# Experts sorted by their rows on the chip, a fixed size for each rank, written out in a row

## The chip, the cores and the metric

The kernel runs on one core of one Trainium2 chip. The time is device time in microseconds (us) of one execution; the median of three runs counts.

## What is computed

A block with gated cross-attention and a gated mixture of experts, on 4 x 512 rows of 512 numbers:

```python
x = x + tanh(g_xattn) * attention(layernorm(x), ctx)      # keys and queries from ctx, softmax over 512
h = layernorm(x)                                          # 2048 rows
scores = softmax(h @ wg_router.T)                         # 32 experts
w, idx = top_k(scores, 6); w = w / sum(w)                 # six experts a row
xe[e] = the rows of h that chose expert e                 # at most 768
g, u = xe @ w_gate[e], xe @ w_up[e]                       # 512 -> 352
ye = (silu(g) * u) @ w_down[e]                            # 352 -> 512
y = sum over the six of w * ye
x = x + tanh(g_ffn) * (y + silu(h @ ws_gate) * (h @ ws_up) @ ws_down)
```

Six choices of 2048 rows are 12,288 rows for 32 experts, 384 on average. Which expert gets how many is known on the chip alone, behind the router. Results are wanted to near float32, so every product of two matrices is made of three matmuls (`product`, lines 1582 to 1586): each operand is held as a rounded high part and a low part, and high x high, high x low and low x high are added up.

## The kernel before

All engines have their own list of instructions, written out by hand, and wait for each other by semaphores. The first part, to about 314 us, is attention, router and the shared network in four rounds, with the last round's shared network (six blocks, `shared_gate_up`) beside the ranking of the rows. In it VectorE's `place` turns the counts that TensorE's `rank_rows` made into a block number and a place for each row and expert, and stores each expert's row count (`rows_i`) and the largest of them (`most_i`). `table_values` and TensorE's `fill_table` make of it, for each expert, a list of row numbers; `finish_tables` writes these lists for two experts at a time.

Then come the 32 experts, number 0 to 31. Their rows go in blocks of 128: three full ones, and a fourth of 64, so that up to 448 rows fit (`MAIN`). For each expert

- SyncE loads the weights to `raw` (`load_raw`), ScalarE writes their high parts and VectorE their low parts (`e_full`, `e_pair`, `e_rest`, `e_down`), one expert ahead;
- POOL gathers the rows from memory, by the list, to four tiles `eg`, two experts ahead, all four blocks of every expert (`gather`);
- TensorE turns each tile in four 128-wide transposes (`turn_e`, line 1851), ScalarE and VectorE write the high and the low part of the result side by side to `eT`, so that the rows of an expert become the columns of its matmuls;
- TensorE makes gate and up from the weights and `eT`, in four groups: two with 24 matmuls each (`gate_up_T`), one of 8 (`gate_up_rest`) and one of 12 (`gate_up_pair`), 68 in all, each on as many columns as the expert has rows; ScalarE and VectorE make silu(g) * u in `eh` and its two parts in `ehT`;
- TensorE multiplies by the down weights, nine matmuls on 512 columns for a full block and six for the block of 64 (`down_T`);
- ScalarE scales the result to `ys`, and POOL adds it to the output in memory by an indirect transfer (`scatter`).

TensorE's order within expert e is: first gate/up group of e, tables for e+3, turns of blocks 0 and 1 of e+1, second group, turns of blocks 2 and 3 of e+1, third and fourth group, down. VectorE's (`dve_expert`) follows it: `make_eh(0)`, low parts of the turns, `h_lo(0)`, low part of the gate weights, in every second expert `finish_tables`, `make_eh(1)`, low parts of blocks 2 and 3, `h_lo(1)`, which the down matmuls wait for, and so on.

An expert has two versions of its code, one for 448 columns and four blocks (`four`), one for 384 and three (`three`); TensorE, VectorE, ScalarE and POOL each load the row count to a register and branch (`rest_of_expert`, line 365). Where there is no fourth block, its semaphores are passed on (`pass_event`, and on POOL a transfer of one number, `pass_transfer`, line 607). Experts 0 and 1 and 28 to 31 are written out; 2 to 27 are a loop of two experts (`main_experts`). A slow path for experts of over 448 rows stands behind it and isn't run.

## Time and profile before

| | |
|---|---|
| median of 3 runs | 1040.39 us (1039.71 to 1043.23) |
| the profiled execution | 1041.64 us |
| its span, first to last instruction | 1039.9 us |
| TensorE matmul busy | 1014.6 us, 98% |
| VectorE / ScalarE / POOL busy | 712.1 / 556.0 / 450.2 us |
| first expert's first matmul, last expert's last | 314.43 and 1030.30 us |

PE is TensorE, PEld its weight loads, DVE VectorE, ACT ScalarE, SP SyncE; a q behind it means the engine's sequencer, which fetches and branches. In a timeline the first number is a start, the second a length, and in brackets stands how long the engine was idle before and what ended it. Matmuls overlap: one lasts longer than the step from its start to the next one's, and the step is what it costs. PEclk is the granted TensorE clock as a share of 2.4 GHz.

### The profile page before, as it was taken

The numbers are of one execution on the slowest core, as the hardware profiler recorded it, in microseconds if no ns is written. First come the engines' busy times: TensorE is split into PE (matmuls) and PEld (weight loads), VectorE is DVE, ScalarE is ACT, GpSimd is POOL, SyncE is SP. The second block draws the span as 40 slices with busy tenths as digits, with TensorE's granted clock in tenths as the row PEclk, the third lists the DMA queues.
The fourth block names the chain that finished last, engine by engine and source line by source line (L and its number), as shares of the span: only waits on it lengthen the run. The fifth ranks groups of instructions, "written<-read, shape, count | busy, mean of one in ns | idle before, by whom it ended". The sixth has DMA issues, their size and how long they took to land. (4 is left out here: it accounts for less than half of the span.)

```text
span 1039.9 us, 17956 instructions
## 1 busy us (share of the span) xinstructions
PE 1014.6 (98%) x5630; PEld 890.8 (86%) x5634; DVE 712.1 (68%) x1406; ACT 556.0 (53%) x1030; POOL 450.2 (43%) x424
## 2 busy tenths in 40 slices
PE   7899999999999989999999999999999999999996
PEld 4688788788888879999989999888998889998985
DVE  5767457356787775777777777776777777777651
ACT  5763354442235554566655655565656655656652
POOL 2202002001032654666456665556566556665523
PEclk9999999999999998999999999999999999999999
DMA  8201200101225875787777877777788767787735
GB/s 307 105 1 41 102 1 31 52 1 71 94 82 179 219 172 135 181 181 198 181 189 188 176 184 184 184 187 182 169 181 212 168 166 206 169 178 189 197 87 68
DMA packets 84403, 150.70 MB, mean 145 GB/s; under 512 B 8288, under 2 KB 43360, under 8 KB 84352
## 3 DMA queue, kind: packets, MB, share of 16 engines
q0 software_dynamic: 26000, 61.23, 30.3%
q1 hardware_dynamic: 57776, 87.77, 26.3%
q10 hardware_dynamic: 576, 1.05, 0.3%
q8 instruction: 29, 0.48, 0.2%
q14 instruction: 22, 0.18, 0.1%
HBM read 113.71 MB, written 36.31 MB: 144 GB/s over the span
## 5 line engine op out<-in xcount | busy, mean ns | idle before, releaser
L591 POOL DMA_INDIRECT out<-ys,add_idx x115 | 257.1, 2236 | 208.9 <-ACT ys L938 183.3
L1584 PE MATMUL bank<-eT,e_full 128*128 128x448 f32 (+1 forms) x512 | 184.8, 361 | 4.8 <-issue 4.8
L1586 PE MATMUL bank<-eT,e_full 128*128 128x448 f32 (+1 forms) x512 | 181.9, 355 | 0.0
L1585 PE MATMUL bank<-eT,e_full 128*128 128x448 f32 (+1 forms) x512 | 181.7, 355 | 0.0
L582 POOL DMA_INDIRECT eg<-xn_rows,idx x128 | 135.2, 1056 | 67.2 <-issue 28.6
L1585 PE MATMUL bank<-e_down,ehT 128*128 128x512 f32 (+1 forms) x288 | 112.9, 392 | 0.0
L1584 PE MATMUL bank<-e_down,ehT 128*128 128x512 f32 (+1 forms) x288 | 112.5, 391 | 0.0
L1586 PE MATMUL bank<-e_down,ehT 128*128 128x512 f32 (+1 forms) x288 | 112.5, 391 | 0.0
L951 ACT ACTIVATE eh<-bank 128x448 f32<-128x448 f32 (+1 forms) x64 | 33.5, 523 | 145.2 <-PE bank L1586 145.2
L1584 PEld LDWEIGHTS bank<-eT,e_full 128*128 128x128 f32 x512 | 97.1, 190 | 10.5 <-issue 5.3
L1585 PEld LDWEIGHTS bank<-eT,e_full 128*128 128x128 f32 x512 | 97.3, 190 | 5.1
L1586 PEld LDWEIGHTS bank<-eT,e_full 128*128 128x128 f32 x512 | 97.0, 189 | 4.5
L1498 DVE TENSOR_TENSOR eh<-bank,eh 128x448 f32<-128x448 f32 (+1 forms) x64 | 38.1, 596 | 90.0 <-ACT eh L951 90.0
L552 POOL TENSOR_SCALAR ve<-mv 128x1 f32<-128x1 f32 (+1 forms) x20 | 5.2, 262 | 208.3 <-DVE mv L1168 196.3
L938 ACT ACTIVATE ys<-bank,w_tab 128x512 f32<-128x512 f32 x96 | 63.9, 688 | 52.8 <-PE bank L1586 52.8
L1085 DVE TENSOR_TENSOR e_full<-raw,e_full 128x1024 fp32r<-128x1024 f32 x64 | 78.3, 1223 | 17.4 <-ACT e_rest L707 17.4
L1339 DVE TENSOR_TENSOR eT<-bank,eT 128x512 fp32r<-128x512 f32 (+1 forms) x128 | 73.7, 617 | 8.0 <-ACT eT L921 7.6
L1292 DVE TENSOR_TENSOR onehot<-iota_s,pos 128x2048 bf16<-128x2048 bf16 x32 | 73.0, 2280 | 0.0
L971 ACT ACTIVATE ehT<-eh 128x448 fp32r<-128x448 f32 (+3 forms) x96 | 53.6, 558 | 32.4 <-DVE eh L1512 23.8
L921 ACT ACTIVATE eT<-bank 128x512 fp32r<-128x512 f32 (+1 forms) x128 | 62.6, 543 | 15.0 <-PE bank L1851 14.1
L1584 PE MATMUL bank<-xnT,gu_hi 128*128 128x512 f32 x176 | 69.9, 397 | 0.0
L1586 PE MATMUL bank<-xnT,gu_lo 128*128 128x512 f32 x176 | 68.7, 390 | 0.0
(228 smaller groups left out, 2273.9 us busy)
## 6 DMA issues: line engine op xcount, KB each, us to landing
raw<-in_L_ffn_w_gate SPq DMA_DIRECT2D x32, 704.0 KB, 5.7
raw<-in_L_ffn_w_up SPq DMA_DIRECT2D x32, 704.0 KB, 4.4
raw<-in_L_ffn_w_down SPq DMA_DIRECT2D x32, 512.0 KB, 4.4
raw<-in_L_ffn_w_down SPq DMA_DIRECT2D x32, 192.0 KB, 4.7
out<-x_sb SPq DMA_DIRECT2D x16, 256.0 KB, 2.0
xn_rows<-xn SPq DMA_DIRECT2D x14, 256.0 KB, 2.0
x_sb<-in_x SPq DMA_DIRECT2D x3, 1024.0 KB, 10.0
ctx_sb<-in_ctx SPq DMA_DIRECT2D x4, 512.0 KB, 4.4
```

The lines of the kernel that those rows point to most:

```text
L582: pool.indirect_dma_start(out=S["eg"][j][:], out_offset=None, in_=xn_dram, in_offset=bass.IndirectOffsetOnAxis(ap=idx_of(q, j), axis=0)).t ...
L591: pool.indirect_dma_start(out=out_rows, in_=ys[j][0:rows, :], in_offset=None, out_offset=bass.IndirectOffsetOnAxis(ap=add_of(q, j)[0:rows, ...
L921: act.activation(eT[q][0][:, :, j * P:j * P + n], src[:, :, 0:n], ACT.Copy).then_inc(eT_hi, 1)
L938: act.activation(ys[j][:], bank[Y_BANK[j]][:], ACT.Copy, scale=column).then_inc(y_scaled, 1)
L971: act.activation(S["ehT"][0:m, t, 0:n], S["eh"][t][0:m, 0:n], ACT.Copy).then_inc(e_hi, 1)
L1085: dve.tensor_tensor(e_full[slot][1][:, :, cols], raw[p][:, :, 0:F2], e_full[slot][0][:, :, cols], ALU.subtract)
L1292: dve.tensor_tensor(S["onehot"][par][:], s_all, pos_e, ALU.is_equal)
L1339: dve.tensor_tensor(eT[q][1][:, :, cols], src[:, :, 0:n], eT[q][0][:, :, cols], ALU.subtract).then_inc(eT_lo, 1)
L1498: dve.tensor_tensor(eh, bank[GU_BANK[t][1]][:, 0:n], eh, ALU.mult).then_inc(e_h, 1)
L1584: pe.matmul(ps, lhs[0], rhs[0], start=start, stop=False)
L1585: pe.matmul(ps, lhs[0], rhs[1], start=False, stop=False)
L1586: return pe.matmul(ps, lhs[1], rhs[0], start=False, stop=stop)
```

## The change

Every expert gets a rank by its row count, largest first, on the chip: VectorE makes a key of count x 32 + number, takes the eight largest four times over, and keeps the expert's number of each key (`order_experts`). A table in the program (`ROWS`) gives each rank a fixed number of rows, from 448 down to 360; the first 19 (`HALVED`) have a fourth block. The rank's number replaces the expert's number everywhere; SyncE (weights) and VectorE (`table_values`) load the expert of a rank to a register (`expert_at`). There are no branches on the row count and no loop: all 32 experts are written out, and each has its matmuls, its steps on VectorE and ScalarE and its scatters on its rank's rows. Where an expert has more rows than its rank's size, the slow path runs, now with four blocks for each expert.

The fourth blocks of two experts are gathered together, 64 rows each, to one tile, and turned together (`turn_halves`); ScalarE and VectorE write one half to the first expert's `eT` and the other to a side tile, and one expert later copy it to the second's. So 10 turns serve the 19 fourth blocks. `finish_tables` writes a list for it (`halves_tab`).

```diff
+    ROWS = ([448] * 2 + [440] * 2 + [432] + [424] * 2 + [416] * 2 + [408] * 3 + [400] * 4 + [392] * 3 + [384] * 5
+            + [376] * 2 + [368] * 3 + [360] * 3)
+    LEAST = 2
+    REST = NBLK - LEAST
+    HALVED = sum(rows > FULL * P for rows in ROWS)
+    blocks_of = lambda e: BLK if ROWS[e] > FULL * P else FULL
+    blocks_to = lambda e: FULL * e + min(e, HALVED)
+    rows_of = lambda e, j: min(P, ROWS[e] - j * P)
...
+        def rows_left(eng):
             eng.wait_ge(most_ready, 1)
-            return eng.value_load(S["most_i"][0:1, 0:1], min_val=0, max_val=T)
-        def rest_of_expert(eng, e, four, three):
-            with eng.If(eng.value_load(S["rows_i"][0:1, bass.ds(e, 1)], min_val=0, max_val=T) > FULL * P):
-                four()
-            with eng.Else():
-                three()
-        def pass_event(eng, event, before, n=1):
-            eng.wait_ge(event, before)
-            eng.sem_inc(event, n)
-        def main_experts(eng, expert):
-            expert(0, 0, 2, 0)
-            expert(1, 1, 2, 0)
-            with eng.Fori(1, E // 2 - 2) as i:
-                expert(2 * i, 0, 2, i)
-                expert(2 * i + 1, 1, 2, i)
-            for e in range(E - 4, E):
+            return eng.value_load(S["most_i"][0:1, 0:1], min_val=0, max_val=E * (T + 1)) > 0
+        def expert_at(eng, k):
+            return eng.value_load(S["order"][0:1, bass.ds(k, 1)], min_val=0, max_val=E - 1)
+        def main_experts(expert):
+            for e in range(E):
                 expert(e, e % 2, min(2, E - 1 - e), e // 2)
...
             sp.wait_ge(attend_done, NT)
+            sp.wait_ge(order_ready, 1)
+            sp.nop(nofuse=True)
+            expert = expert_at(sp, 0)
             for p in range(3):
-                load_raw(0, p)
+                load_raw(0, p, expert)
+            expert = expert_at(sp, 1)
             for lt in range(3):
                 store_shared(B - 1, lt)
-            load_raw(1, GATE)
-            load_raw(1, UP)
+            load_raw(1, GATE, expert)
+            load_raw(1, UP, expert)
             store_shared(B - 1, 3)
-            load_raw(1, DOWN)
-            with sp.Fori(2, E) as e:
+            load_raw(1, DOWN, expert)
+            for e in range(2, E):
+                expert = expert_at(sp, e)
                 for p in range(3):
-                    load_raw(e, p)
-            with sp.If(most_rows(sp) > MAIN):
+                    load_raw(e, p, expert)
...
+            def gather_halves(i):
+                pool.tensor_copy(S["halves_at"][:], S["halves_tab"][:, bass.ds(i, 1)]).then_inc(halves_idx, 1)
+                pool.wait_ge(halves_idx, i + 1)
+                pool.nop(nofuse=True)
+                pool.indirect_dma_start(out=S["eg"][FULL][:], out_offset=None, in_=xn_dram,
+                                        in_offset=bass.IndirectOffsetOnAxis(ap=S["halves_at"][:], axis=0)
+                                        ).then_inc(eg_in[FULL], 16)
...
-            def pass_transfer(event):
-                pool.nop(nofuse=True)
-                pool.dma_start(S["unused"][0:1, 0:1], xn_dram[T:T + 1, 0:1]).then_inc(event, 16)
...
-                    for j in range(BLK):
-                        pool.wait_ge(eT_psum, BLK * (e + 1) + j + 1)
+                    for j in range(FULL):
+                        pool.wait_ge(eT_psum, FULL * (e + 1) + j + 1)
                         gather(e + 2, q, j)
-                def four():
-                    experts_before_added(e)
-                    for j in range(BLK):
-                        scatter(e, q, j)
-                def three():
-                    experts_before_added(e)
-                    for j in range(FULL):
-                        scatter(e, q, j)
-                    pass_transfer(added[FULL])
-                rest_of_expert(pool, e, four, three)
+                    if q == 0 and e + 2 < HALVED:
+                        pool.wait_ge(halves_psum, i + 1)
+                        gather_halves(i + 1)
+                experts_before_added(e)
+                for j in range(blocks_of(e)):
+                    scatter(e, q, j)
...
+            def halves_hi_part(e, i):
+                act.wait_ge(halves_psum, i + 1)
+                src = bank[e0_bank(e, FULL)][:].rearrange("p (c t) -> p c t", t=P)
+                act.activation(eT[0][0][:, :, FULL * P:MAIN], src[:, :, 0:HALF], ACT.Copy).then_inc(eT_hi, 1)
+                act.activation(S["side"][0][:], src[:, :, HALF:P], ACT.Copy).then_inc(side_hi, 1)
+            def side_hi_part(i):
+                act.wait_ge(side_hi, i + 1)
+                act.activation(eT[1][0][:, :, FULL * P:MAIN], S["side"][0][:].bitcast(F32), ACT.Copy).then_inc(eT_hi, 1)
...
-                link(dve.tensor_reduce(S["most"][:], bank[1][:, 0:E], AX, ALU.max))
-                dve.tensor_copy(S["rows_i"][:], bank[1][:, 0:E])
-                dve.tensor_copy(S["most_i"][:], S["most"][:]).then_inc(most_ready, 1)
...
+            def order_experts():
+                dve.wait_ge(ranked, 1)
+                for q in range(2):
+                    dve.wait_ge(xn_stored[q], 16 * (1 + NT // 2))
+                dve.wait_ge(iota_done, 11 + len(set(ROWS)))
+                key, keys = S["key"], S["keys"]
+                link(dve.scalar_tensor_tensor(key[:], bank[1][:, 0:E], float(E), iota_e[:], ALU.mult, ALU.add))
+                for k in range(0, E, 8):
+                    dve.nop(nofuse=True)
+                    link(dve.max(keys[:, k:k + 8], key[:]))
+                    if k + 8 < E:
+                        link(dve.scalar_tensor_tensor(key[:], key[:], keys[:, k + 7:k + 8], key[:], ALU.is_lt, ALU.mult))
+                link(dve.tensor_copy(S["keys_i"][:], keys[:]))
+                dve.tensor_scalar(S["order"][:], S["keys_i"][:], E - 1, None, ALU.bitwise_and).then_inc(order_ready, 1)
+                link(dve.tensor_tensor(S["over"][:], keys[:], most_key[:], ALU.subtract))
+                link(dve.tensor_reduce(S["most"][:], S["over"][:], AX, ALU.max))
+                dve.tensor_scalar(S["most_i"][:], S["most"][:], 0.0, None, ALU.max).then_inc(most_ready, 1)
+                dve.wait_ge(order_ready, 1)
...
+                expert = expert_at(dve, e)
...
+                for n in range(2):
+                    dve.tensor_scalar(S["halves_tab"][n * HALF:(n + 1) * HALF, bass.ds(i, 1)],
+                                      S["t2"][0:HALF, n, FULL:FULL + 1], zero_row[0:HALF, 0:1], None, ALU.add)
...
+            def halves_lo_part(e, i):
+                dve.wait_ge(eT_hi, blocks_to(e) + BLK)
+                dve.wait_ge(side_hi, i + 1)
+                src = bank[e0_bank(e, FULL)][:].rearrange("p (c t) -> p c t", t=P)
+                cols = slice(FULL * P, MAIN)
+                dve.tensor_tensor(eT[0][1][:, :, cols], src[:, :, 0:HALF], eT[0][0][:, :, cols], ALU.subtract
                                   ).then_inc(eT_lo, 1)
+                dve.tensor_tensor(S["side"][1][:], src[:, :, HALF:P], S["side"][0][:], ALU.subtract
+                                  ).then_inc(side_lo, 1)
+            def side_lo_part(e, i):
+                dve.wait_ge(side_lo, i + 1)
+                dve.tensor_copy(eT[1][1][:, :, FULL * P:MAIN], S["side"][1][:].bitcast(F32)).then_inc(eT_lo, 1)
...
+            order_experts()
             place()
...
-                        eT_lo_part(e + 1, 1 - q, 3)
+                        if q and e + 1 < HALVED:
+                            halves_lo_part(e + 1, i + 1)
+                        elif e + 1 < HALVED:
+                            side_lo_part(e + 1, i)
...
-                def four():
-                    body(MAIN)
+                body(ROWS[e])
+                if e < HALVED:
                     dve.wait_ge(half_copied, e + 1)
                     dve.tensor_tensor(half_sum[0:HALF, :], bank[Y_BANK[FULL]][0:HALF, :], half_lo[0:HALF, :], ALU.add
                                       ).then_inc(half_added, 1)
-                def three():
-                    body(FULL * P)
-                    pass_event(dve, half_added, e)
-                rest_of_expert(dve, e, four, three)
...
+            def turn_halves(e, i):
+                pe.wait_ge(eg_in[FULL], 16 * (i + 1))
+                pe.wait_ge(eT_lo, blocks_to(e) + 1 if e else 2)
+                for c in range(KD):
+                    ins = pe.transpose(bank[e0_bank(e, FULL)][:, c * P:(c + 1) * P],
+                                       S["eg"][FULL][:, c * P:(c + 1) * P], ident[:])
+                ins.then_inc(halves_psum, 1)
...
-                        turn_e(e + 1, 3)
+                        if q and e + 1 < HALVED:
+                            turn_halves(e + 1, i + 1)
...
-                        pe.wait_ge(eT_lo, BLK * (e + 1) + BLK)
+                        pe.wait_ge(eT_lo, blocks_to(e + 2))
+                        if q and e + 1 < HALVED:
+                            pe.wait_ge(side_lo, i + 2)
...
-                def four():
-                    body(MAIN, BLK)
-                def three():
-                    body(FULL * P, FULL)
-                rest_of_expert(pe, e, four, three)
-            main_experts(pe, pe_expert)
-            with pe.If(most_rows(pe) > MAIN):
+                body(ROWS[e], blocks_of(e))
```

On TensorE, between the second and the third gate/up group, an expert of the loop had this (`eg` is the gathered tile, `e_rest` the third group's weights; REGISTER_ALU and ISA are register work):

```order
L1586 MATMUL bank<-eT_0,e_full_1 128x448
L1844 REGISTER_ALU
L1851 MATMUL bank<-ident,eg 128x128 x4
L1849 ISA
L1851 MATMUL bank<-ident,eg 128x128 x4
L1893 REGISTER_ALU
L1896 MATMUL bank<-eT_0,e_rest 128x448
```

The fifth expert now has this, one group of turns and 432 columns:

```order
L1641 MATMUL bank<-eT_1,e_full_0 128x432
L1642 MATMUL bank<-eT_0,e_full_1 128x432
L1905 MATMUL bank<-ident,eg 128x128 x4
L1958 MATMUL bank<-eT_0,e_rest 128x432
L1958 MATMUL bank<-eT_1,e_rest 128x432
```

The turn of the fourth block and the register work are gone there.

On TensorE, from the last down matmul of one expert to the first of the next, in the loop:

```order
L1586 MATMUL bank<-e_down_0,ehT 128x512
L367 UNCONDITIONAL_BRANCH
L379 UNCONDITIONAL_BRANCH
L379 ISA
L365 TENSOR_LOAD rows_i
L365 ISA x2
L365 COMPARE_AND_BRANCH
L1878 REGISTER_ALU
L1879 ISA
L1881 ISA
L1584 MATMUL bank<-eT_0,e_full_0 128x448
```

and now, at the same place between two experts of 384 rows:

```order
L1640 MATMUL bank<-e_down_0,ehT 128x512
L1641 MATMUL bank<-e_down_1,ehT 128x512
L1642 MATMUL bank<-e_down_0,ehT 128x512
L1640 MATMUL bank<-eT_0,e_full_0 128x384
L1641 MATMUL bank<-eT_1,e_full_0 128x384
```

The load of the row count and the branches have left TensorE's list.

On VectorE, behind the ranking, the end of `place` and the shared network's next step stood so (`pos` is a row's place in its block, `silu` the shared network's tile):

```order
L1275 CAST pos<-rank_i 128x512 [waits route]
L1276 TENSOR_REDUCE most<-bank 128x1 [waits route]
L1277 CAST rows_i<-bank 128x32 [waits route]
L1278 CAST most_i<-most 128x1
L1239 TENSOR_TENSOR silu<-bank,silu 128x512 [waits silu_done]
```

Now the sort stands ahead of `place`; this is its end, behind the key and three more pairs of a MAX and a comparison:

```order
L1302 MAX keys<-key 128x8 [waits route]
L1305 CAST keys_i<-keys 128x32 [waits route]
L1306 TENSOR_SCALAR order<-keys_i 128x32 [waits route]
L1307 TENSOR_TENSOR over<-keys,most_key 128x32
L1308 TENSOR_REDUCE most<-over 128x1 [waits route]
L1309 TENSOR_SCALAR most_i<-most 128x1 [waits route]
L1282 SCALAR_TENSOR_TENSOR rank<-bank,others_from 128x512 [waits xn_stored0,xn_stored1,ranked,order_ready]
```

Three instructions left the end of `place`, and thirteen came ahead of it.

## Rows read from the trace of the kernel before

**Rows 1.** Stretches: us, each engine busy (x instructions), PEclk, DMA share, GB/s.
```profile
413.69:946.12 532.43, 532.43 (x3133) 483.30 (x3132) 399.38 (x754) 314.45 (x580) 317.75 (x240) 1.00 0.76 184
```

**Rows 2.** Stretches of one expert each; columns as in rows 1.
```profile
338.40:361.95 23.55, 23.55 (x134) 20.98 (x133) 16.57 (x29) 13.90 (x26) 14.63 (x13) 1.00 0.80 202
457.51:477.78 20.27, 20.27 (x128) 18.96 (x127) 15.60 (x34) 12.15 (x24) 12.94 (x10) 1.00 0.78 194
521.64:545.19 23.55, 23.55 (x134) 20.98 (x133) 17.97 (x31) 12.96 (x25) 13.65 (x10) 1.00 0.75 186
390.50:413.69 23.19, 23.19 (x127) 21.89 (x128) 11.45 (x20) 11.05 (x22) 8.44 (x9) 0.87 0.55 119
```

**Rows 3.** Timeline, TensorE: start us, us, engine line op out<-in.
```profile
471.08 0.33 PE L1584 MATMUL bank<-eT,e_pair 128*128 128x384 f32 x1
471.25 0.33 PE L1585 MATMUL bank<-eT,e_pair 128*128 128x384 f32 x1
...
471.60 0.39 PE L1584 MATMUL bank<-e_down,ehT 128*128 128x512 f32 x1
...
477.78 0.37 PE L1584 MATMUL bank<-eT,e_full 128*128 128x448 f32 x1
```

**Rows 4.** Groups by form: count | busy us, mean ns | idle before.
```profile
L1584 PE MATMUL bank<-eT,e_full 128*128 128x448 f32 x304 | 112.7, 371 | 0.0
```

**Rows 5.** Timeline, TensorE, with idle time before and what ended it.
```profile
385.27 0.39 PE L1922 MATMUL bank<-e_down,ehT 96*128 96x512 f32 x1
390.50 0.68 PE L1584 MATMUL bank<-eT,e_full 128*128 128x384 f32 x1 [4.84 <-issue]
```

**Rows 6.** Line 365: ns min/median/max, first and last start.
```profile
L365 PEldq COMPARE_BRANCH  x51: 65/169/4318, 311.3 to 1009.4; - x51
...
L365 DVEq TENSOR_LOAD <-rows_i x32: 300/305/549, 318.3 to 1013.8; - x32
```

**Rows 7.** Timeline, TensorE, two groups of turns.
```profile
532.73 1.03 PE L1851 MATMUL bank<-ident,eg 128*128 128x128 f32 x8
533.52 1.87 PE L1896 MATMUL bank<-eT,e_rest 128*128 128x448 f32 x8
```

**Rows 8.** Timeline, VectorE, from the router's logits to the first expert's weights.
```profile
253.00 0.19 DVE L1199 TENSOR_TENSOR logit<-bank,logit_lo 128x32 f32<-128x32 f32 x1
253.29 0.20 DVE L1180 MAX8 top<-logit 128x8 f32<-128x32 f32 x1
253.59 0.09 DVE L1184 MATCH_VALUE_LOAD top_at<-top,logit 128x8 f32 x1
...
276.92 0.19 DVE L1276 TENSOR_REDUCE most<-bank 128x1 f32<-128x32 f32 x1
...
278.00 0.69 DVE L1239 TENSOR_TENSOR silu<-bank,silu 128x512 f32<-128x512 f32 x1 [0.60 <-ACT silu L788]
...
286.98 0.69 DVE L1239 TENSOR_TENSOR silu<-bank,silu 128x512 f32<-128x512 f32 x1
...
300.86 1.23 DVE L1085 TENSOR_TENSOR e_full<-raw,e_full 128x1024 fp32r<-128x1024 f32 x1 [0.77 <-ACT e_rest L707]
```

**Rows 9.** Timeline, TensorE, fifth block of the shared network.
```profile
288.05 0.39 PE L1584 MATMUL bank<-xnT,gu_hi 128*128 128x512 f32 x1
```

**Rows 10.** Timeline, VectorE, an expert with table steps.
```profile
462.50 0.56 DVE L1498 TENSOR_TENSOR eh<-bank,eh 128x384 f32<-128x384 f32 x1 [1.32 <-ACT eh L951]
...
470.30 0.58 DVE L1519 TENSOR_TENSOR ehT<-eh,ehT 128x384 fp32r<-128x384 f32 x1
```

**Rows 11.** DMA queues, 0 to 314.43 and 946.12 to 1030.3 us: packets, MB, share.
```profile
q8 instruction: 12, 0.20, 0.3%
...
q8 instruction: 8, 0.13, 0.7%
```

**Rows 12.** DMA issues: KB each, median us from issue to landing.
```profile
raw<-in_L_ffn_w_gate SPq DMA_DIRECT2D x32, 704.0 KB, 5.7
...
out<-ys,add_idx POOLq DMA_INDIRECT x115, 5.2
```

194 lines of the change are left out of this document (105 added, 89 removed).

## Prediction

> **What bounds the kernel now.** I read the stretches first, the expert stage then expert by expert, and last the two ends of that stage. From 413.69 to 946.12 us TensorE is busy in all of the 532.43 us at a granted clock of 1.00 (the 2.4 GHz level), while VectorE has 399.38 us and the other two less [rows 1]. Busy alone proves little, since matmuls overlap; the steps do. One matmul on 384 columns follows the other after 0.17 us, a down matmul after 0.23 us, and the next expert's first matmul follows the last down matmul without a gap [rows 3]. An expert of 384 rows takes 20.27 us, one of 448 rows 23.55 us, the same when written out straight (338.40 to 361.95) as inside the loop (521.64 to 545.19) [rows 2]. So in this stage TensorE's own list of work is the time, and register work and branches cost it nothing, with one exception: at 385.27 us the last down matmul is issued, 390.50 us the next one, 4.84 us of idle that ends by "issue" [rows 5], and one compare-and-branch of TensorE's sequencer lasted 4318 ns where the median is 169 [rows 6]. The expert after it took 23.19 in place of 20.27 us at a mean granted clock of 0.87 [rows 2]: part of it at the 1.2 GHz level, after TensorE had stood still.
>
> **Fewer columns.** 304 matmuls of one kind on 448 columns, 16 an expert, mean 19 experts of 448 and 13 of 384 [rows 4], 13,504 columns in all. The new table adds up to 12,744: 760 fewer. The price of a column is the difference of the two experts: 23.55 - 20.27 = 3.28 us, of which six more down matmuls are 6 x 0.229 (27 take 471.60 to 477.78 us, [rows 3]) = 1.37. The rest, 1.91 us over 64 columns, is 29.8 ns a column, for all 68 matmuls that read it. 760 x 29.8 ns = **22.7 us less**. It lies on the engine that sets the time and nothing hides it. Upper end: no fixed part in a step, so 0.173 us (three steps from 471.08 to 471.60, [rows 3]) over 384 columns, times 68: 30.6 ns a column, 23.3. Lower end: the 2.4 GHz level alone, 0.417 ns x 68 = 28.3 ns, 21.5; and 18.6 if sizes under 384, 136 of the 760 columns, buy nothing. I take 22.7, which two kinds of expert in this very stage show.
>
> **Fewer turns.** Before, each expert's rows are turned in four groups of four 128-wide matmuls; now three, and one group for every two experts of more than 384 rows: 96 + 10 in place of 128, 22 fewer. Eight take from 532.73 to 533.52 us [rows 7], so four take 0.40, or 0.44 if the last of the eight is the short one. 22 x 0.42 = **9.2 us less** (8.7 to 9.6).
>
> **No branches.** The 5.22 us from 385.27 to 390.50 fall back to one step of 0.23, so 5.0 less, and the slow clock behind it, 23.19 - 20.27 = 2.9: **7.9 us less**. The other branches cost TensorE nothing today, so nothing more is gained.
>
> **A longer start.** Sorting puts thirteen instructions on VectorE ahead of the ranks, and takes three away. A MAX8 and what follows it start 0.30 us apart, and what leads to one starts 0.29 ahead [rows 8]; four and four of these are 2.36 us. The other five, at 0.2 like the reduction of 0.19 [rows 8], are 1.0: together 3.4 us. The three that go stood between 276.92 and 278.00, where VectorE then waited for ScalarE anyway [rows 8], so the next step begins 3.4 - 1.1 = 2.3 us later. Then the first expert number is loaded into a register, behind a wait; such a load takes up to 549 ns [rows 6], with its register work about 0.7. The product that this delays ended at 286.98 + 0.69 = 287.67, and TensorE's next block of the shared network began at 288.05 [rows 8, 9]: 0.38 us of slack. TensorE then waits 2.3 + 0.7 - 0.4 = **2.6 us more** (1.5 if the load hides behind the step before, 4 if the second one shows too). Nothing gives that back, since TensorE has no idle time behind it. SyncE now loads the first expert's weights behind the sort, near 276 us. VectorE first uses them at 300.86 us [rows 8], so I cost that at nothing: the shared network's work covers it. Without the cover it would be the 5.7 us that such a load takes to land [rows 12].
>
> **Other engines.** The turn for two experts gives ScalarE and VectorE three short steps for two in a pair of experts, with smaller tiles elsewhere. SyncE and VectorE now load one register an expert where four engines did. POOL loses 22 gathers and 13 dummy transfers; nobody waited for either. These I cost at nothing, because TensorE has no wait in this stage that they could shorten. The nearest wait that could grow is VectorE's in every second expert, which also builds tables: the low part is written 470.30 + 0.58 = 470.88 us and TensorE's down matmuls start at 471.60 [rows 3, 10], 0.7 us of slack. There VectorE gets two tiny table instructions more and one step on 64 columns less, about even. TensorE comes to its down matmuls 0.4 us earlier for the turn that is gone, and at 360 rows 0.7 for 24 columns, of which VectorE's start moves along by a third: the slack falls to between 0.3 and -0.2. At worst 0.5 us over the stage. The tail loses one tiny transfer behind the last scatter, worth as much. I set the two against each other.
>
> **Sum.** 1041.64 (profiled execution, 1.7 around a span of 1039.9) - 22.7 - 9.2 - 7.9 + 2.6 = 1004.4; the median of the runs, 1040.39, is 1.25 lower than that execution, so **1003 us**.
>
> **Rivals.**
> *VectorE becomes the bound.* If its register load and added table steps stand open in each second expert, 14 experts lose the 0.75 us (0.55 of load [rows 6], 0.2 of register work) that the used-up slack no longer covers, some 10 us: 1013. For it: slack of 0.7 [rows 3, 10]. Against: VectorE waits for ScalarE once more at 462.50 us, 1.32 us [rows 10], behind the place of the load. Chance 0.10.
>
> *The clock falls at the start.* A wait of 2.6 us could send TensorE to the 1.2 GHz level as the 4.84 us did [rows 5]: 2.9 more, 1006. Chance 0.08.
>
> *Columns stop counting.* If the weight load set the step below 384 columns, 136 columns buy nothing, 4.1 us: 1007. Against: turns, which load weights too, follow each other at 0.10 us [rows 7], under the 0.16 that 360 columns need. Chance 0.05. The Trainium skill (TensorE: Matmul & The Clock Gate, Back-to-back issue gap) goes further and gives sustained steps of 81 ns at 128 columns and 131 ns at 512. By it a column would be worth 0.13 ns a matmul, an estimate of 6.7 us for the change, and the time 1019. This trace differs: 0.17 us at 384 columns [rows 3], so I give that none of the chance.
>
> *Straight code can't be supplied, and it is slower.* The loop's code is fetched once: from 413.69 to 946.12 us no code packet moves. Now all 32 experts' code is. TensorE stands for 5.0 + 2.9 = 7.9 us whenever code is late, so from five such waits on the gain of 37 is gone; ten give 1082. The last four experts, written out, moved 8 packets of the larger code queue, so 64 or so are to come. Against: those 8, and the 12 before the experts [rows 11], stopped TensorE nowhere; the one wait was at a jump. Chance 0.03, and 0.04 for one to four waits (1011 to 1035). The Trainium skill (Runtime: NRT & Kernel Launch, Instruction fetch mechanics) says code is fetched ahead in order and mostly hidden, and a taken branch to code not loaded waits. By that rule this rival has no case; both stretches above agree.
>
> *The fixed sizes don't hold.* If a sorted expert exceeds its size, the slow path runs 32 x 4 rounds, each of which waits for its scatter, 5.2 us [rows 12]: at least 666 us more, 1670. The table must fit the router's counts; 19 sizes over 384 do match the trace [rows 4]. Chance 0.02.
>
> **How the numbers follow.** The forecast has 0.68. Its lower end: columns 23.3, turns 9.6, start 1.5, and 1 us of the tail, 1000; the runs of before reach 0.7 under their median, so 999. Its upper end: columns 21.5, turns 8.7, start 4 and 0.5 of VectorE, 1007. The clock, the column floor and VectorE reach to 1013, and one code wait or two of the small ones together to 1014. I take 999 to 1014, which leaves out some 0.12. 0.3% of this kernel is 3 us and about what a measurement can tell; faster by more has 0.94 (all but many code waits and the slow path), no change 0.02, slower 0.04.
>
> **What would show it.** In the trace after, an expert takes 23.5 us at 448 rows and about 19.1 at 360, falling 0.24 for each 8 rows; 424 turning matmuls in place of 512; no idle of some 5 us ended by "issue"; one TensorE wait of 2 to 3 us on VectorE between 288 and 292 us; the first expert starts near 317. The prediction is wrong if an expert's time doesn't follow its columns, if TensorE waits for VectorE ahead of down matmuls or for code, or if the experts of one size differ by more than 0.5 us without a turn between them.

## The result and the profile after

The changed kernel takes 1015.8 us (median of 4 runs, 1014.56 to 1016.03), the kernel before 1040.9 us (4 runs): a ratio of 0.9754, 95% interval 0.9742 to 0.9765. It is 25.1 us faster; the forecast was 37, and 1015.8 lies above its range. The profiled execution took 1015.64 us against the 1004.4 us of the sum.

Those 11.2 us stand in three places. The first expert starts at 319.10 us, 4.7 later than before; 2.6 were forecast. From there to the last down matmul it is 681.56 us; 715.87 before, less columns, turns and branches as forecast, is 676.07. Behind that matmul come 13.1 us, 9.6 before. So 2.1 + 5.5 + 3.5 us are missing, and 0.1 around the span. The 1.25 us that were taken off for the median weren't there: this execution lies at the median.

From the page of the changed kernel, the busy time of each engine (share of the span, instructions):

```profile
span 1013.8 us, 15860 instructions
...
PE 982.8 (97%) x5542; PEld 870.0 (86%) x5545; DVE 712.0 (70%) x1444; ACT 552.9 (55%) x1026; POOL 438.1 (43%) x410
```

Its stretches, columns as in rows 1: the whole expert stage, then one expert of 448 rows, two of 384 (the twentieth and the twenty-third) and one of 360.

```profile
319.10:1000.66 681.56, 678.27 (x4042) 624.22 (x4041) 511.98 (x999) 412.47 (x759) 391.44 (x282) 1.00 0.74 176
342.64:366.18 23.54, 23.54 (x135) 20.97 (x134) 17.79 (x32) 14.13 (x27) 15.40 (x13) 1.00 0.78 196
743.48:763.41 19.93, 19.93 (x124) 18.55 (x123) 15.39 (x25) 12.76 (x24) 13.84 (x9) 1.00 0.80 188
804.22:824.71 20.49, 20.11 (x124) 18.43 (x123) 15.92 (x35) 12.02 (x23) 11.64 (x8) 1.00 0.78 184
946.16:964.85 18.69, 18.69 (x109) 17.53 (x107) 11.85 (x21) 11.84 (x23) 8.42 (x8) 1.00 0.75 199
```

Against [rows 1, 2]: TensorE was busy in all of the 532.43 us of [rows 1], and is now in 678.27 of 681.56 us. The second 384 expert takes 0.56 us more than the first with the same matmuls. All of experts 20 to 28 (counted from 0) have such a wait; together they take 182.8 us.

**Waits in the experts.** Timelines of the changed kernel in experts 22 and 23: VectorE first (`halves_tab` is the list for pairs, `ehT` the low part of h), then TensorE with one of its weight loads (PEld).

```profile
815.25 0.42 DVE L1362 TENSOR_SCALAR halves_tab<-t,zero_row 64x1 int32<-64x1 f32 x2
...
815.91 0.55 DVE L1547 TENSOR_TENSOR eh<-bank,eh 128x384 f32<-128x384 f32 x1
...
819.02 0.55 DVE L1551 TENSOR_TENSOR rest<-bank,part 64x384 f32<-64x384 f32 x1 [1.36 <-ACT part L980]
...
821.90 0.56 DVE L1569 TENSOR_TENSOR ehT<-eh,ehT 96x384 fp32r<-96x384 f32 x1 [0.59 <-ACT ehT L994]
```

```profile
821.74 0.39 PE L1642 MATMUL bank<-e_down,ehT 128*128 128x512 f32 x1
822.51 0.19 PEld L1640 LDWEIGHTS bank<-e_down,ehT 96*128 96x128 f32 x1 [0.80 <-DVE ehT L1569]
822.51 0.50 PE L1640 MATMUL bank<-e_down,ehT 96*128 96x512 f32 x1 [0.38 <-DVE ehT L1569]
...
828.73 0.34 PE L1642 MATMUL bank<-eT,e_full 128*128 128x384 f32 x1
829.38 0.60 PE L1817 MATMUL bank<-vals,onehot 128*128 128x54 bf16 x16 [0.31 <-DVE vals L1331]
```

The 96-row part of the down matmuls starts 0.77 us behind its predecessor in place of 0.23: TensorE waits for the third low part. In the next expert the tables start 0.65 us behind the matmul before them, for VectorE's table values. At these gaps each of the nine experts loses some 0.5 us, at most 0.7, and the step behind a gap is longer too (0.34 us in place of 0.23 behind the first).

The third low part and the matmul that needs it in the kernel before, in the 384 expert of [rows 10], VectorE and then TensorE:

```profile
474.89 0.56 DVE L1519 TENSOR_TENSOR ehT<-eh,ehT 96x384 fp32r<-96x384 f32 x1 [0.59 <-ACT ehT L971]
```

```profile
475.50 0.19 PEld L1584 LDWEIGHTS bank<-e_down,ehT 96*128 96x128 f32 x1
475.72 0.40 PE L1584 MATMUL bank<-e_down,ehT 96*128 96x512 f32 x1
```

The third low part was ready at 475.45. The matmul came 0.27 us later, but the weight load ahead of it, which is what waits, began at 475.50, only 0.05 behind the low part, and 0.05 is also what passes where TensorE waits (822.46 to 822.51). In all eight even 384 experts of the kernel before the load begins 0.04 to 0.07 us behind; in the odd ones, which write no tables, some 0.9. So next to no slack was left here. The prediction had read 0.7, at the first down matmul. In the changed kernel the low part is ready 0.30 us later in its expert (18.24 us from its start, 17.94 before), and TensorE, without the wait, would be there 0.46 earlier.

**The start.** Timelines of the changed kernel, TensorE and then VectorE, and the stretch of slow clock. They answer [rows 8, 9].

```profile
287.99 0.39 PE L1642 MATMUL bank<-xnT,gu_lo 128*128 128x512 f32 x1
290.99 0.50 PE L1640 MATMUL bank<-xnT,gu_hi 128*128 128x512 f32 x1 [2.62 <-DVE silu L1253]
```

```profile
286.79 0.31 DVE L1321 TENSOR_TENSOR in_blk<-iota_a,blk 128x144 bf16<-128x144 f32 x1 [1.03 <-issue]
...
290.26 0.68 DVE L1253 TENSOR_TENSOR silu<-bank,silu 128x512 f32<-128x512 f32 x1
```

```profile
291.62:295.03 3.41, 3.41 (x10) 2.63 (x9) 3.32 (x4) 0.47 (x1) 0.00 (x0) 0.50 0.00 0
```

The product that ended at 287.67 now ends at 290.94, 3.27 us later (3.0 forecast); in the 1.03 us of "issue" stands the register load with its register work, put at 0.7. TensorE waits 2.62 us, as forecast, and then runs 3.41 us at 0.50 of its clock, the 1.2 GHz level: the rival with the clock, at about half the price it was given (eight matmuls 0.427 apart in place of 0.227, some 1.6 us).

**Turns and code.** Turning matmuls in the stage (in all 384 and 40, against 512 before), and the code queue:

```profile
L1905 PE MATMUL bank<-ident,eg x372: 270/272/308, 324.0 to 974.0; 128*128 128x128 f32 x186
...
L1914 PE MATMUL bank<-ident,eg x36: 272/273/273, 354.2 to 710.9; 128*128 128x128 f32 x36
```

```profile
q8 instruction: 33, 0.54, 0.3%
```

TensorE has no idle of some 5 us by "issue" any more. 33 packets of code came in during the stage (64 or so were forecast for the experts; 12 and 8 came in the stretches of [rows 11]), and no wait of TensorE there was for code.

**The end.** Near the end of its list each engine has an instruction DRAIN. GpSimd's, and SyncE's, which follows the landing of the last scatter (duration in ns, then start in us), in the changed kernel:

```profile
L83 POOLq DRAIN  x1: 9849/9849/9849, 1003.7 to 1003.7; - x1
...
L83 SPq DRAIN  x1: 13/13/13, 1009.5 to 1009.5; - x1
```

In the kernel before:

```profile
L75 POOLq DRAIN  x1: 6020/6020/6020, 1033.6 to 1033.6; - x1
...
L75 SPq DRAIN  x1: 13/13/13, 1038.7 to 1038.7; - x1
```

GpSimd's DRAIN ended 0.9 us behind SyncE's before, and 4.1 us now; the other engines' had ended.

### The profile page after: what moved, and what is told of

It is laid out like the page before. It is cut to its first block, busy times and chain, and to the rows that moved or that the text cites. A ratio compares the mean times of both kernels' runs of the same rounds, so it can differ in the third digit from the quotient of the medians.

```text
span 1013.8 us, 15860 instructions
## 1 busy us (share of the span) xinstructions
PE 982.8 (97%) x5542; PEld 870.0 (86%) x5545; DVE 712.0 (70%) x1444; ACT 552.9 (55%) x1026; POOL 438.1 (43%) x410
## 4 chain that ended last, share of the span: by engine, by line
PE 82%; DVE 9%; ACT 4%; issue 3%; DMA 1%; DVEq 0%; POOLq 0%; POOL 0%; SPq 0%; ACTq 0%
PE bank L1640 22%; PE bank L1641 22%; PE bank L1642 22%; PE bank L1958 4%; PE bank L1905 4%; PE bank L1660 2%; PE bank L1817 1%; PE bank L1983 1%; PE bank L1984 1%; DVE e_full L1099 1%; ACT e_full L717 1%; PE bank L1739 1%; DMA prob<-in_L_ffn_wg_router 1%; DVE x_sb L1174 1%; ACT ehT L994 1%
## 5 line engine op out<-in xcount | busy, mean ns | idle before, releaser
L615 POOL DMA_INDIRECT out<-ys,add_idx x115 | 271.9, 2364 | 193.2 <-ACT ys L961 167.9
L1640 PE MATMUL bank<-eT,e_full 128*128 128x384 f32 (+11 forms) x512 | 177.9, 348 | 0.0
L1641 PE MATMUL bank<-eT,e_full 128*128 128x384 f32 (+11 forms) x512 | 175.4, 343 | 0.0
L1642 PE MATMUL bank<-eT,e_full 128*128 128x384 f32 (+11 forms) x512 | 175.4, 343 | 0.0
L597 POOL DMA_INDIRECT eg<-xn_rows,idx x96 | 105.1, 1095 | 48.4 <-POOL idx L592 21.5
L974 ACT ACTIVATE eh<-bank 128x384 f32<-128x384 f32 (+11 forms) x64 | 32.2, 503 | 104.6 <-PE bank L1642 104.1
L1547 DVE TENSOR_TENSOR eh<-bank,eh 128x384 f32<-128x384 f32 (+11 forms) x64 | 36.5, 571 | 56.1 <-ACT eh L974 56.0
L1640 PE MATMUL bank<-xnT,gu_hi 128*128 128x512 f32 x176 | 70.7, 402 | 2.6 <-DVE silu L1253 2.6
L994 ACT ACTIVATE ehT<-eh 128x384 fp32r<-128x384 f32 (+23 forms) x96 | 51.7, 539 | 39.1 <-DVE eh L1561 22.9
L1374 DVE TENSOR_TENSOR eT<-bank,eT 128x512 fp32r<-128x512 f32 x96 | 63.1, 685 | 12.7 <-ACT eT L932 12.5
L1641 PE MATMUL bank<-xnT,gu_hi 128*128 128x512 f32 x176 | 69.2, 393 | 0.0
```

Of the source, the lines that this page charges most:

```text
L597: pool.indirect_dma_start(out=S["eg"][j][:], out_offset=None, in_=xn_dram, in_offset=bass.IndirectOffsetOnAxis(ap=idx_of(q, j), axis=0)).t ...
L615: pool.indirect_dma_start(out=out_rows, in_=ys[j][0:rows, :], in_offset=None, out_offset=bass.IndirectOffsetOnAxis(ap=add_of(q, j)[0:rows, ...
L994: act.activation(S["ehT"][0:m, t, 0:n], S["eh"][t][0:m, 0:n], ACT.Copy).then_inc(e_hi, 1)
L1374: dve.tensor_tensor(eT[q][1][:, :, cols], src, eT[q][0][:, :, cols], ALU.subtract).then_inc(eT_lo, 1)
L1640: pe.matmul(ps, lhs[0], rhs[0], start=start, stop=False)
L1641: pe.matmul(ps, lhs[0], rhs[1], start=False, stop=False)
```

## Theory and rivals

The theory is that columns, turns and branches give what was forecast, that VectorE takes 5 us of it back in the three-block experts, and that the start takes 2. The rivals are that columns count for less below some size, that the start is late for another reason than the sort, and that the gaps in experts 20 to 28 belong to ScalarE or to TensorE's own order. For the end there was no theory. Below, "first" is the first expert's start and "stage" the time from there to the last down matmul (319.10 and 681.56 us in the changed kernel). Ratios are to the kernel before; the changed kernel's is 0.9754.

## Experiments on the start

**No sort** (the list is 0, 1, 2, ..., so that an expert with more rows than its place holds loses rows; the work on the chip is otherwise the same).

```diff
-                key, keys = S["key"], S["keys"]
...
-                dve.tensor_scalar(S["most_i"][:], S["most"][:], 0.0, None, ALU.max).then_inc(most_ready, 1)
+                dve.tensor_copy(S["order"][:], iota_e[:]).then_inc(order_ready, 1)
+                dve.tensor_scalar(S["most_i"][:], iota_e[:, 0:1], 0.0, None, ALU.mult).then_inc(most_ready, 1)
```

> The changed kernel without its sort: the list of experts is 0, 1, 2, ... and the flag for the slow path is 0, so experts with more rows than their place holds lose rows; the sizes of the places and all other work are the same. If the late start comes from the sort's 3.2 us in VectorE's list, TensorE waits under 1 us at the shared expert's gate and up tiles near 288 us, the clock does not fall there, the first expert starts near 315 us instead of 319.1 and the whole is 1011 to 1012 us. Rival: the start is late for another reason (the register load ahead of the first table values, the weights that now wait for the list); then the first expert stays near 319 and the time near 1016.

1012.35 us, ratio 0.9722 (0.9709 to 0.9736); first 316.10, stage 681.51. TensorE at the place of the wait:

```profile
289.62 0.50 PE L1630 MATMUL bank<-xnT,gu_hi 128*128 128x512 f32 x1 [0.57 <-DVE silu L1253]
```

The wait falls from 2.62 to 0.57 us, the clock stays up, and the start gives back 3.0 us. The sort is the cause of that much. Starts of one and the same code differ too: with no edit ahead of the experts the first one began between 318.4 and 320.6 us, as the clock stayed up or was low for longer.

**The sort kept, its neighbours reordered.**

```diff
+            shared_h(last, 2)
+            shared_h_lo(last, 2)
             dve.wait_ge(routed, B)
             table_values(0, 0)
-            shared_h(last, 2)
-            shared_h_lo(last, 2)
-            table_values(1, 1)
             shared_h(last, 3)
+            table_values(1, 1)
             shared_h_lo(last, 3)
             shared_h(last, 4)
             finish_tables(0)
-            shared_h_lo(last, 4)
             shared_h(last, 5)
+            shared_h_lo(last, 4)
...
+            shared_gate_up(B - 1, 5)
             fill_table(0, 0, 0)
             fill_table(1, 1, 0)
-            shared_gate_up(B - 1, 5)
```

> The changed kernel with its sort, but in VectorE's list the shared expert's product 2 stands ahead of the first table values, 3 between the two table values, and in TensorE's list the last gate/up tile stands ahead of the two tables. If the sort costs only because the products wait behind it, TensorE has no wait over 1 us between 280 and 310 us, the clock keeps its full level there, the first expert starts at 315 to 316 us instead of 319.1 and the whole is 1012 to 1013 us, though the sort is kept. Rival: VectorE's list as a whole is the bound there and the wait only moves to the tables or to the first down product: the first expert stays at 318 to 320 us, 1015 to 1017.

1012.44 us, ratio 0.9728 (0.9714 to 0.9741); first 315.82. Behind 280 us one wait is left on TensorE there, with the clock at its full level:

```profile
301.11 0.50 PE L1640 MATMUL bank<-dn_hi,hT_hi 128*128 128x512 f32 x1 [0.56 <-DVE hT_lo L1262]
```

So the sort needn't cost what it did: most of the cost came from its standing ahead of a product that TensorE waited for. With the order alone 3.3 of the 4.7 us come back.

## Experiments on the expert stage

**One size as before** (448 for 19, 384 for 13).

```diff
-    ROWS = ([448] * 2 + [440] * 2 + [432] + [424] * 2 + [416] * 2 + [408] * 3 + [400] * 4 + [392] * 3 + [384] * 5
-            + [376] * 2 + [368] * 3 + [360] * 3)
+    ROWS = [448] * 19 + [384] * 13
```

> The changed kernel with places of 448 (19 of them) and 384 rows (13), the number of four- and three-block experts of the kernel before. If a column costs what the steps show, each 448 expert takes 23.1 (even) or 23.55 us (odd), the 384 ones 19.9 to 20.5, the stage is 704 instead of 681.6 us and the whole 1038 us: within 0.3 to 0.5% of the kernel before, since turns and branches (together 17 us) are then paid back by the later start (4.7), the longer end (3.5) and VectorE's gaps. Rival: the time comes mostly from branches and turns, and columns count little: under 1025.

1037.04 us, ratio 0.9963 (0.9950 to 0.9976). Its stage, and experts of 448 (even, odd) and 384 rows (odd, even):

```profile
365.73:388.84 23.11, 23.11 (x131) 20.54 (x129) 17.23 (x40) 14.01 (x26) 13.99 (x12) 1.00 0.74 170
388.84:412.37 23.53, 23.53 (x134) 20.97 (x133) 17.64 (x31) 14.12 (x27) 12.89 (x10) 1.00 0.75 173
761.96:781.78 19.82, 19.82 (x125) 18.50 (x123) 14.88 (x24) 12.82 (x24) 13.24 (x9) 1.00 0.81 194
822.61:843.10 20.49, 20.14 (x124) 18.43 (x123) 15.90 (x35) 12.02 (x23) 11.65 (x8) 1.00 0.78 184
318.35:1021.93 703.58, 700.38 (x4042) 632.29 (x4041) 518.07 (x999) 417.23 (x759) 387.50 (x282) 1.00 0.74 172
```

703.58 - 681.56 = 22.0 us for 760 columns; 22.7 were forecast. All the rest of the change, turns, branches, sort, waits and end, is worth 4 us together. The wait shows at 384 rows already: it is not the small sizes that bring it. Both kernels have these waits, and they hide a part of what the small sizes save: experts 24 to 28 differ by 1.0 us in all, while in a run below without the waits an expert of 376 or 368 rows takes 0.1 or 0.5 us less than one of 384 (1.7 for the five).

**The table block behind the second low part.**

```diff
                     weights(GATE)
-                    if left == 2 and q == 0 and e:
-                        finish_tables(i + 1)
                     make_eh(1, n)
...
                     h_lo(1, n)
-                    if e == 0:
-                        finish_tables(1)
+                    if left == 2 and q == 0:
+                        finish_tables(i + 1)
```

> The changed kernel with the table block of even experts (1.7 us of VectorE) moved behind the second remainder of h, where VectorE waits 1.4 us for ScalarE. If the chain VectorE - ScalarE - VectorE behind the table block is what holds TensorE in experts 20 to 28, the gaps of 0.72 to 0.77 us before the 96-row parts of even experts close, most of the 0.65 to 0.85 us gaps before the tables of odd experts too, these nine experts take 19.4 to 19.9 us instead of 20.0 to 20.5 (178 us in all instead of 182.8) and the whole is 1011 to 1012 us. Rival 1: ScalarE's own list or TensorE's order sets those gaps: they stay, 1016. Rival 2: the tables come too late for GpSimd's gathers and TensorE waits at the turning: over 1018.

1015.81 us, ratio 0.9752 (0.9739 to 0.9765): there is no gain, since the theory and the second rival came true together. The profiled execution took 1017.94 us, the longest of five. In it experts 20 to 24 fell to 19.74 to 20.07 us. But in 25, 27 and 29 TensorE stood idle for 2.1, 2.2 and 0.9 us at the turning, in 27 the clock fell too, and the stage became 683.97. GpSimd's gathers, VectorE beside the long one (the first two and the last row of its run, and what follows), and TensorE:

```profile
858.10 1.40 POOL L597 DMA_INDIRECT eg<-xn_rows,idx  x1 [0.82 <-POOL idx L592]
859.80 8.23 POOL L597 DMA_INDIRECT eg<-xn_rows,idx  x1 [0.30 <-issue]
868.33 0.95 POOL L597 DMA_INDIRECT eg<-xn_rows,idx  x1 [0.30 <-issue]
```

```profile
859.76 0.55 DVE L1569 TENSOR_TENSOR ehT<-eh,ehT 96x376 fp32r<-96x376 f32 x1 [0.58 <-ACT ehT L994]
860.22 1.22 DVE L1099 TENSOR_TENSOR e_full<-raw,e_full 128x1024 fp32r<-128x1024 f32 x1
...
866.58 0.60 DVE L1331 TENSOR_TENSOR vals<-in_blk,w 128x432 bf16<-128x432 bf16 x1
867.79 0.55 DVE L1547 TENSOR_TENSOR eh<-bank,eh 128x376 f32<-128x376 f32 x1 [0.62 <-ACT eh L974]
```

```profile
870.45 0.66 PE L1903 MATMUL bank<-ident,eg 128*128 128x128 f32 x4 [2.14 <-DMA eg<-xn_rows,idx]
```

Tables 2 us later in the expert put the second gather at the start of VectorE's run of ten instructions without a pause. Its issue, which takes the next gather 0.95 us, ended at 868.03, 0.85 us behind that run.

**Without the pair list's two operations where no pair is left.**

```diff
-                for n in range(2):
+                for n in range(2 if 2 * i < HALVED else 0):
                     dve.tensor_scalar(S["halves_tab"][n * HALF:(n + 1) * HALF, bass.ds(i, 1)],
```

> The changed kernel without the two 0.2 us VectorE operations of the pair list where no pair is left to list (experts 18 to 28), nothing else. The run with the tables moved showed that VectorE's table block is what TensorE waits for there. So: the gap of even experts 20 to 28 shrinks by about the 0.3 to 0.4 us that the two operations add to the block (from 0.75 to 0.35 to 0.45 us), those of odd experts stay (0.65 to 0.85), the nine experts take 181 us instead of 182.8, the whole 1014 us. Rival: the two operations are hidden and the gaps stay, 1016.

1014.07 us, ratio 0.9740 (0.9727 to 0.9754). The even experts fell from 20.49 to 20.02 us at 384 rows, and to 19.7 and 19.8 at 368; the odd ones stayed; stage 679.16, 2.4 us less. Two operations of 0.2 us cost TensorE 0.45 us in every even expert.

**The table block ahead of the weights, list operations left out as above.**

```diff
+                    if left == 2 and q == 0 and e:
+                        finish_tables(i + 1)
                     weights(GATE)
-                    if left == 2 and q == 0 and e:
-                        finish_tables(i + 1)
                     make_eh(1, n)
```

> The changed kernel with the table block of even experts moved ahead of the weight remainders, into 0.6 us in which VectorE waits for ScalarE, and without the pair list's operations where no pair is left. The tables come 2 us earlier than with the block behind the second remainder of h, so GpSimd's gathers are not late. If VectorE's list is the bound in experts 20 to 28 and nothing else, the gaps of even experts close and those of odd experts fall to 0.2 to 0.3 us, no wait stands at the turning, the nine experts take 177.5 to 179 us instead of 182.8 and the whole is 1011 to 1012 us. Rival: what is won at these gaps is lost at the turning again (GpSimd's issues held up by VectorE), as in the run with the tables moved back: 1014 to 1017.

1009.54 us, ratio 0.9702 (0.9688 to 0.9715). Its stage, and the expert of 804.22 above:

```profile
319.92:995.95 676.03, 675.77 (x4043) 624.71 (x4041) 510.04 (x987) 412.76 (x759) 394.04 (x282) 1.00 0.73 177
803.78:823.62 19.84, 19.84 (x124) 18.53 (x123) 15.84 (x34) 12.01 (x23) 12.38 (x8) 1.00 0.79 190
```

676.03 us is to a tenth what columns, turns and branches had been forecast to leave. Experts 20 to 28 take 177.3 us; one wait of 0.4 is left, at the tables of expert 27. So the 5.5 us of the stage were VectorE's list, not ScalarE's or TensorE's order, which this run leaves as they were.

**Turns as before** (a fourth tile is gathered and turned for every expert, and no list for pairs is written).

```diff
-                    for j in range(FULL):
-                        pool.wait_ge(eT_psum, FULL * (e + 1) + j + 1)
+                    for j in range(BLK):
+                        pool.wait_ge(eT_psum, BLK * (e + 1) + j + 1)
                         gather(e + 2, q, j)
...
                         turn_e(e + 1, 2)
-                        if q and e + 1 < HALVED:
-                            turn_halves(e + 1, i + 1)
+                        turn_e(e + 1, 3)
```

> The changed kernel with the turning of the kernel before: a fourth tile of its own is gathered and turned for every expert, four transposes each, and nothing is listed for pairs. Sizes, sort and straight program stay. A turn of four matmuls takes 0.42 us and 22 of them come back (9.2 us), but in experts 20 to 28 TensorE waited for VectorE, by 0.5 us an expert, and there the longer list of TensorE only fills that wait, the more so as the two list operations go: 1019 to 1021 us, 4 to 5 over the changed kernel, with no gap at the 96-row parts of even experts. Rival 1: the turns count in full, 1024 to 1025. Rival 2: they were hidden, 1016. The closing DRAIN of GpSimd also tells here: if the gathers in pairs make it long, it ends 1.1 to 1.3 us after the last transfer again; otherwise 4.3.

1020.1 us, ratio 0.9796 (0.9783 to 0.9809). Its stage, and an even 384 expert:

```profile
319.32:1005.73 686.41, 685.56 (x4130) 634.18 (x4129) 507.96 (x973) 413.17 (x763) 406.12 (x294) 1.00 0.76 183
808.99:829.25 20.26, 20.26 (x128) 18.95 (x127) 15.54 (x34) 12.28 (x24) 12.58 (x9) 1.00 0.81 196
```

Without the waits a turn is 20.26 - 19.84 = 0.42 us, and 686.41 - 676.03 = 10.4, 1.1 of it in more waits at odd tables, is 9.3 for 22 turns. In the changed kernel as it is, turning together and its list bring half: 686.41 - 681.56 = 4.9 us, since in experts 20 to 28 TensorE came earlier only to wait.

**TensorE's experts alone written out in the kernel before, branches kept.**

```diff
-            main_experts(pe, pe_expert)
+            for e in range(E):
+                pe_expert(e, e % 2, min(2, E - 1 - e), e // 2)
```

> The kernel before, with the experts of TensorE alone written out in a row and its branches kept (each expert has its four-block and its three-block code behind a comparison); the other engines keep their loops. If TensorE stalls where a branch leads into code that has not been run before, as at the first three-block expert of the kernel before (4.9 us, once), it now stalls at most experts: 20 to 32 times some 5 us, and the falls of the clock behind them: 1150 us or more. Then the branches had to go before the code could be written out. Rival: code in a row is brought in ahead of a branch too: no more than one stall, 1033 to 1042.

1038.66 us, ratio 0.9977 (0.9967 to 0.9986). The theory of a stall at each branch fell: TensorE waits at the start of three experts. The two longest of these waits:

```profile
387.47 0.41 PE L1584 MATMUL bank<-eT,e_full 128*128 128x384 f32 x1 [1.47 <-issue]
...
584.34 0.41 PE L1584 MATMUL bank<-eT,e_full 128*128 128x384 f32 x1 [1.08 <-issue]
```

The 4.84 us of [rows 5] become 1.47, without a slow clock behind them. Writing out alone gives back 2.7 us by the medians (1041.34 before), and 4.4 in the stage of the profiled execution (711.47 us), of the 7.9. The Trainium skill (Runtime: NRT & Kernel Launch, Instruction fetch mechanics) has code fetched ahead in order, while a taken branch to code not loaded waits. The traces agree: the waits of this run stand at the experts' branches, and the changed kernel, without branches, has none for code.

**Both remedies together** (the reordered start, the table block ahead, no idle list operations).

> The changed kernel with both remedies that held: the shared expert's products and its last gate/up tile put ahead of the tables at the start (alone 3.4 us under the changed kernel), and the table block of even experts ahead of the weight remainders with the idle list operations left out (alone 6.3 us under it). If the two waits are separate, the gains add: the first expert starts near 316, the nine experts 20 to 28 take 177.5 us, the whole is 1006 us. Rival: they share something (the clock, GpSimd's late issues) and the whole stays at 1008 or above.

1007.54 us (1006.58 to 1008.5), ratio 0.9676 (0.9663 to 0.9690): faster than both kernels, 0.8% under the changed one. First is 316.26, stage 676.11; the gains add up, so the two waits were separate.

## Experiments on the end

The question is why GpSimd's DRAIN ends later behind SyncE's than the 0.9 us of the kernel before.

**A 4-byte transfer behind the last scatter**, as the kernel before had one:

```diff
+            pool.dma_start(S["unused"][0:1, 0:1], xn_dram[T:T + 1, 0:1]).then_inc(added[FULL], 16)
```

> The changed kernel with one transfer of 4 bytes issued by GpSimd behind the last scatter, as the kernel before had there. If the closing DRAIN of GpSimd (9.85 us, ending 4.4 us after the last scatter had landed, against 6.02 and 1.3 us before) is long because the last thing in GpSimd's queue is an indirect transfer, it takes 6 us again and the whole is 1012 us. Rival: the DRAIN's length hangs on something else (the number of transfers, the length of the program, chance): it stays between 6 and 10 us whatever is last, and the time near 1016.

1016.02 us. GpSimd's DRAIN ended 4.2 us behind SyncE's, so the kind of the last transfer is not the cause.

**GpSimd's experts alone written out in the kernel before:**

```diff
-            main_experts(pool, pool_expert)
+            for e in range(E):
+                pool_expert(e, e % 2, min(2, E - 1 - e), e // 2)
```

> The kernel before, with the experts of GpSimd alone written out in a row (its branches kept), all other engines in their loop. If the closing DRAIN is long because GpSimd's program is a straight row, it ends some 4.4 us after the last transfer has landed, as in the changed kernel (1.1 to 1.3 us in the kernel before), and the whole is 3 us over the kernel before, 1044. Rival: something else of the change makes it long: it stays at 1.1 to 1.3 us and the time at 1041.

1041.03 us, ratio 0.9996. The DRAIN ended 1.0 us behind, so GpSimd's straight list is not the cause.

**35 such transfers in the version with both remedies:**

```diff
+                pass_transfer(e)
...
+            for n in range(3):
+                pass_transfer(E + n)
```

> The version with both remedies (1007.5 us), with 35 transfers of 4 bytes on GpSimd's queue, one behind every expert and three at the end, so that GpSimd issues 256 transfers as in the kernel before. So far the closing DRAIN ended 1.1 to 1.2 us after the last transfer had landed with 256 transfers, 3.4 us with 243 and 4.3 to 4.4 us with 221 or 222. If their number sets it, it ends 1.1 to 1.5 us after the landing again and the whole is 1004 to 1005 us. Rival: the number is chance, the transfers only cost GpSimd time: 4.3 us again, 1007 to 1009.

1009.11 us. The DRAIN ended 5.1 us behind, so their number is not the cause.

**A wait for the last scatters ahead of GpSimd's end, in the version with both remedies:**

```diff
             main_experts(pool_expert)
+            main_added(pool)
```

> The version with both remedies (1007.5 us); GpSimd waits until its last scatters have landed before it goes on to its end. If the closing DRAIN waits for the transfers and then needs its time, it still ends 4.3 us after the landing or later (1007.5 to 1009 us). Rival: the DRAIN's 10 us run from its own start, whatever the transfers do: then it starts 5.5 us later and the whole is 1012 to 1013 us. If it is short once the transfers are done (under 1 us), the whole is 1004 us.

1011.1 us, ratio 0.9715 (the profiled execution took 1013.38). The DRAIN, begun when all had landed:

```profile
L83 SPq DRAIN  x1: 13/13/13, 1003.2 to 1003.2; - x1
L83 POOLq DRAIN  x1: 7342/7342/7342, 1004.1 to 1004.1; - x1
```

It has 7.3 us of its own, which do not wait for the scatters; in the kernel before, transfers in flight included, it took 6.0.

**GpSimd's slow path left out, in the version with both remedies:**

```diff
-            with pool.If(rows_left(pool)):
...
```

> The version with both remedies (1007.5 us) without GpSimd's part of the slow path, its flag load and its branch; that path is not taken with these inputs, so the work done is the same. If the branch over that code at the end makes the DRAIN long, it ends 1.2 us after the last landing and the whole is 1004 us. Rival: the branch has no part in it: 4.3 us, 1007 to 1008.

1007.19 us. The DRAIN ended 4.0 us behind, so the branch over that code is not the cause.

**All engines' experts but SyncE's written out in the kernel before:**

```diff
         def main_experts(eng, expert):
-            expert(0, 0, 2, 0)
-            expert(1, 1, 2, 0)
-            with eng.Fori(1, E // 2 - 2) as i:
...
-            for e in range(E - 4, E):
+            for e in range(E):
```

> The kernel before with its experts written out in a row on TensorE, VectorE, ScalarE and GpSimd, its branches kept. If the closing DRAIN of GpSimd is long because the programs of the other engines are straight rows, it ends 4.3 us after the last landing (1.1 to 1.2 with GpSimd's or TensorE's row alone). Rival: 1.2 us again; then the cause is none of the straight programs. As to the branches: TensorE's row alone had waits of 1.9, 1.5 and 0.5 us with the branches kept (1038.7 us); with all rows no more than that is expected, 1037 to 1042.

1037.92 us, ratio 0.9974. The DRAIN ended 0.9 us behind, so the straight lists are not the cause. What makes the DRAIN end 3 us later stays open. With turns as before it ended 3.1 us behind SyncE's in place of 4.1, so the gathers in pairs may have a part; that is not shown.

## Why the prediction was wrong

**Columns, turns, branches: right.** Columns brought 22.0 us against 22.7, turns 9.3 against 9.2 (18.69 us at 360 rows where 19.1 was named: these experts, 109 matmuls in place of 124, fill no table). Taking the branches away has no run of its own. The idle of 4.84 us and the slow expert behind it, together 7.9 by [rows 2, 5], are gone from the trace; as what is left of the stage, 715.87 - 676.03 - 22.0 - 9.3, they come to 8.5. So the terms are known to some 0.6 us, and that the stage of 676.03 us without VectorE's waits meets the forecast 676.07 so closely is in part luck. Straight code was supplied, as the prediction held.

**"Other engines at nothing" failed**, the largest miss: 5.5 us where at most 0.5 stood. Two steps of it were wrong. The slack of 0.7 us was read where the down matmuls begin; TensorE asks VectorE once more, 18 matmuls on, and there next to none was left. So the turn that is gone and the two list operations (0.42, and 0.45 as measured) went into a wait, at 384 rows already. The same late VectorE holds the tables of the next expert, a wait that was not priced. TensorE waiting for VectorE ahead of down matmuls is one of the signs of being wrong that the prediction names. The rival "VectorE becomes the bound" was thus the true one in kind, but with another price and cause: its register load, 0.30 us at the median, opened no gap in VectorE's list in these experts, and the two list operations, which were set about even with a step on 64 columns less, weren't even with it.

**The start: the mechanism right, the term 2.1 us short.** The wait was named to 0.02 us, with some luck: the register load took 0.3 us more than put, and TensorE came to the wait 0.2 later than before. The fall of the clock behind it, given 0.08, came and cost 1.6 us. It is not certain: it came in six of the seven traces with this wait, and with one size as before the same wait left the clock up. The other 0.5 us are TensorE's coming 0.2 later, for a reason not sought, 0.2 by which the wait is longer in steps (3.00 us in place of 0.23), and 0.1 in the step behind it.

**The end failed**: "the tail loses one tiny transfer" took the transfer for what ended last. It was GpSimd's DRAIN, which had not been read; it ends 3.1 us later against SyncE's, and why stays open.

## What to carry to other kernels

Price every wait of the bounding engine on an engine that "has time", not the nearest one only, and read the slack at the weight load, not at the matmul behind it: where there is next to none, shortening the bound and adding two operations of 0.2 us both end in the same wait. Where work is added to a list, look for the instruction behind it that the bound waits for; moving that ahead gave back 3.3 us of 4.7, without touching the sort.

## What the runs showed of the hardware

A GpSimd issue that begins with VectorE's run of instructions can be held for the whole run: 8.23 us against 0.95 in the run with tables later. The Trainium skill (SBUF — State Buffer, SBUF: two separate sides) says that a VectorE instruction with two inputs in SBUF can hold the port pair that the two engines share for its whole length, against a GpSimd instruction that reads SBUF. This run agrees in the wait (the issue reads its list `idx`), but it lasted over ten instructions, not one, and that the port is its cause no run here shows.

Sizes do not pay evenly. In the version with both remedies, experts of 384, 376 and 368 rows, columns as in rows 1:

```profile
800.14:819.98 19.84, 19.84 (x124) 18.53 (x123) 15.84 (x34) 12.00 (x23) 12.38 (x8) 1.00 0.80 190
839.84:859.58 19.74, 19.74 (x125) 18.46 (x123) 15.75 (x34) 11.95 (x23) 12.37 (x8) 1.00 0.79 190
879.36:898.71 19.35, 19.35 (x124) 18.05 (x123) 15.46 (x33) 11.91 (x23) 12.29 (x8) 1.00 0.80 194
```

The first eight rows save 0.10 us, the next eight 0.39; the mean is the 0.24 of the forecast.
